# One load of x instead of two, and raw slots convolved with the normalisation folded into the band matrix

## What was changed

x is loaded once, unshifted, into `x` (named `raw`). For the first seven groups (14 slots) the input isn't normalised: for each slot a matrix `mix = near * gain + identity` is built, and the matmuls of the raw slot with it give x plus the convolution in PSUM; ScalarE copies it to x1, without an addition. What the mean would have taken off is the same for all channels of a token; three small matmuls (`moved_by`) work it out, and it is added to the last shift of the first two chunks. The other nine groups are normalised into `xn`, split into f16 parts, convolved and added to x as before. Since the slots are no longer shifted, each group takes the neighbouring column with matmuls of half the output partitions. The constants lie in one tensor, one band matrix of f32 is no longer loaded, the chunks lie differently by one slot, and the order of the instructions on each engine and of the stores is new. Its core:

```diff
-A_CHUNKS = ((0, 5), (5, 9), (9, 17), (17, 25), (25, 33))
+A_CHUNKS = ((0, 6), (6, 10), (10, 18), (18, 26), (26, 32))
 B_CHUNKS = ((0, 6), (6, 14), (14, 22), (22, 28), (28, 32))
 GROUP = 2
 N_OUT = len(B_CHUNKS)
@@ -32,13 +31,17 @@
 
 WARM = 40
 
-PIECES = ((0, 3),) + tuple((j, j + 2) for j in range(3, IN_SLOTS, 2))
 
 F32_GROUPS = 7
-SPLITS = ((14, 17), (17, 21), (21, 25), (25, 29), (29, 33))
+F32_SLOTS = GROUP * F32_GROUPS
+
+PIECES = ((0, 3),) + tuple((j, j + 2) for j in range(3, F32_SLOTS, 2))
+SPLITS = ((13, 17), (17, 21), (21, 25), (25, 29), (29, 32))
 SPLIT_LO = SPLITS[0][0]
 
-LOADS = ((0, 2), (2, A_CHUNKS[0][1])) + A_CHUNKS[1:]
+LOADS = ((0, 2), (2, 6), (6, 10), (10, 18), (18, 26), (26, 32))
+
+OWN_SHIFT = next(a for a, (lo, hi) in enumerate(A_CHUNKS) if hi > F32_SLOTS)
...
-            lo, hi = SPLITS[i]
-            for p in sorted({piece_of(j) for j in range(lo, hi)}):
-                wait_normalised(eng, p)
-
         def norm(eng, j):
 
-            eng.wait_ge(norm_ready, chunk_of(j) + 1)
-            eng.tensor_scalar(xin[:, j, :], xin[:, j, :], norm_gain[:, j:j + 1], norm_shift[:, j:j + 1], ALU.mult,
-                              ALU.add).then_inc(n_ready[piece_of(j)], 1)
+            eng.wait_ge(norm_ready, chunk_of(j) - OWN_SHIFT + 1)
+            eng.tensor_scalar(xn[:, j - SPLIT_LO, :], x[:, j, :], norm_gain[:, j:j + 1], norm_shift[:, j:j + 1],
+                              ALU.mult, ALU.add).then_inc(n_ready[split_of(j)], 1)
+
+        def mix_of(eng, j):
+
+            eng.wait_ge(in_gain_ready, chunk_of(j) + 1)
+            eng.wait_ge(cst_loaded, 16)
+            eng.scalar_tensor_tensor(mix[:, j, :], near, norm_gain[:, j:j + 1], identb, ALU.mult,
+                                     ALU.add).then_inc(mix_ready[piece_of(j)], 1)
+
+        def copy_group(eng, gr):
+            eng.wait_ge(conv_done, gr + 1)
+            eng.tensor_copy(x1[:, gr * GROUP:(gr + 1) * GROUP, :].rearrange("p w c -> p (w c)"),
+                           ps[:, BANK_CONV + gr % 2, :]).then_inc(x1_copied[gr], 1)
 
         def high(eng, i):
             lo, hi = SPLITS[i]
-            wait_split_normalised(eng, i)
-            eng.tensor_copy(nhi[:, lo - SPLIT_LO:hi - SPLIT_LO, :], xin[:, lo:hi, :]).then_inc(hi_ready[i], 1)
+            own = slice(lo - SPLIT_LO, hi - SPLIT_LO)
+            eng.wait_ge(n_ready[i], hi - lo)
+            eng.tensor_copy(nhi[:, own, :], xn[:, own, :]).then_inc(hi_ready[i], 1)
 
         def low(eng, i):
 
             lo, hi = SPLITS[i]
             own = slice(lo - SPLIT_LO, hi - SPLIT_LO)
-            wait_split_normalised(eng, i)
+            eng.wait_ge(n_ready[i], hi - lo)
             eng.wait_ge(hi_ready[i], 1)
-            eng.tensor_tensor(nlo[:, own, :], xin[:, lo:hi, :], nhi[:, own, :], ALU.subtract).then_inc(lo_ready[i], 1)
+            eng.tensor_tensor(nlo[:, own, :], xn[:, own, :], nhi[:, own, :], ALU.subtract).then_inc(lo_ready[i], 1)
 
         def width_of(b):
...
             def load_in(i):
                 lo, hi = LOADS[i]
-                sp.dma_start(xin[:, lo:hi, :], xin_d[:, lo:hi, :]).then_inc(xin_loaded[i], 16)
-
-            def load_out(b):
-                lo, hi = B_CHUNKS[b]
-                sp.dma_start(x1[:, lo:hi, :], x_d[:, lo:hi, :]).then_inc(x1_loaded[b], 16)
+                sp.dma_start(x[:, lo:hi, :], x_d[:, lo:hi, :]).then_inc(xin_loaded[i], 16)
 
 
             load_in(0)
             load_in(1)
-            sp.dma_start(bandf[:, :, :], bandf_d).then_inc(bandf_loaded, 16)
+            sp.dma_start(cst[:, :], cst_d).then_inc(cst_loaded, 16)
             load_in(2)
-            load_out(0)
             load_in(3)
+            sp.dma_start(weights[:, :], weights_d).then_inc(w_loaded, 16)
             load_in(4)
-            sp.dma_start(weights[:, :], weights_d).then_inc(w_loaded, 16)
-            load_out(1)
-            sp.dma_start(halves[:, :], halves_d).then_inc(halves_loaded, 16)
             sp.dma_start(band[:, :, :], band_d).then_inc(band_loaded, 16)
             load_in(5)
-            sp.dma_start(cst[:, :], cst_d).then_inc(cst_loaded, 16)
-            for b in range(2, N_OUT):
-                load_out(b)
 
             def store(b, half):
                 lo, hi = B_CHUNKS[b]
@@ -413,14 +417,14 @@
                 sp.wait_ge(hot_added[b], 1)
                 store(b, 0)
...
             def add_convolution(gr):
-                b = next(b for b in range(N_OUT) if gr in groups_of(b))
-                if gr == groups_of(b)[0]:
-                    v.wait_ge(x1_loaded[b], 16)
-                cols = x1[:, gr * GROUP:(gr + 1) * GROUP, :]
+                two = slice(gr * GROUP, (gr + 1) * GROUP)
                 v.wait_ge(conv_done, gr + 1)
-                v.tensor_tensor(cols, ps[:, BANK_CONV + gr % 2, :].rearrange("p (w c) -> p w c", w=GROUP), cols,
-                                ALU.add).then_inc(x1_done, 1)
+                v.tensor_tensor(x1[:, two, :], ps[:, BANK_CONV + gr % 2, :].rearrange("p (w c) -> p w c", w=GROUP),
+                                x[:, two, :], ALU.add).then_inc(x1_copied[gr], 1)
 
             def x1_statistics(gr):
-                v.wait_ge(x1_done, gr + 1)
+                v.wait_ge(x1_copied[gr], 1)
                 out_st.count(v.bn_stats(out_stat[:, gr * GROUP:(gr + 1) * GROUP, :].rearrange("p w n -> p (w n)"),
                                         x1[:, gr * GROUP:(gr + 1) * GROUP, :].rearrange("p w c -> p c w")))
                 out_stats_by[gr] = out_st.n
...
+            def moved_out():
+                v.wait_ge(moved_done, 1)
+                v.tensor_copy(moved[:, :], ps[:, BANK_Y, 0:F32_SLOTS]).then_inc(moved_read, 1)
...
             def out_gain(b):
                 cols = slice(*B_CHUNKS[b])
                 after("out_rstd", b)
                 ln.count(v.tensor_scalar(gain[:, cols], rstd[:, cols], 1.0, None, ALU.add))
-                v.scalar_tensor_tensor(shift[:, cols], out_stat[:, cols, 1], -1.0, rstd[:, cols], ALU.mult,
-                                       ALU.mult).then_inc(fin_ready, 1)
+                if B_CHUNKS[b][0] >= F32_SLOTS:
+                    v.scalar_tensor_tensor(shift[:, cols], out_stat[:, cols, 1], -1.0, rstd[:, cols], ALU.mult,
+                                           ALU.mult).then_inc(fin_ready, 1)
+                else:
+                    step(v.scalar_tensor_tensor(shift_raw[:, cols], out_stat[:, cols, 1], -1.0, rstd[:, cols],
+                                                ALU.mult, ALU.mult), "out_gain", b)
+
+            def out_offset(b):
+                cols = slice(*B_CHUNKS[b])
+                after("out_gain", b)
+                v.wait_ge(moved_read, 1)
+                v.tensor_tensor(shift[:, cols], shift_raw[:, cols], moved[:, cols], ALU.add).then_inc(fin_ready, 1)
 
             def marks(b):
                 lo, hi = B_CHUNKS[b]
...
             x_statistics(0, 0)
+            x_statistics(0, 4)
             x_statistics(0, 2)
-            x_statistics(0, 3)
             in_root_inverse(0)
             in_quotient(0)
             in_deviation(0)
             in_gain(0)
-            in_shift(0)
-            x_statistics(1, 5)
-            x_statistics(1, 7)
+            x_statistics(1, 8)
+            x_statistics(1, 6)
+            mix_of(v, 2)
+            mix_of(v, 1)
             in_root_inverse(1)
+            mix_of(v, 3)
             in_quotient(1)
-            norm(v, 0)
-            norm(v, 1)
+            mix_of(v, 4)
             in_deviation(1)
+            mix_of(v, 5)
             in_gain(1)
-            in_shift(1)
-            norm(v, 3)
-            norm(v, 6)
-            norm(v, 5)
-            norm(v, 7)
-            add_convolution(0)
-            x_statistics(2, 15)
-            x_statistics(2, 13)
-            x_statistics(2, 11)
-            x_statistics(2, 9)
-            add_convolution(1)
+            x_statistics(2, 16)
+            x_statistics(2, 14)
+            x_statistics(2, 12)
+            x_statistics(2, 10)
+            x1_statistics(0)
             in_root_inverse(2)
-            x_statistics(3, 23)
+            mix_of(v, 8)
             in_quotient(2)
-            x_statistics(3, 19)
             in_deviation(2)
-            x_statistics(3, 17)
...
+            def mix_of(eng, j):
+
+                eng.wait_ge(in_gain_ready, chunk_of(j) + 1)
+                eng.wait_ge(cst_loaded, 16)
+                mc.count(eng.tensor_scalar(mix[:, j, :], near, norm_gain[:, j:j + 1], None, ALU.mult))
+                mc.wait()
+                eng.tensor_tensor(mix[:, j, :], mix[:, j, :], identb, ALU.add).then_inc(mix_ready[piece_of(j)], 1)
...
-            norm(pool, 2)
+            mix_of(pool, 0)
+            mix_of(pool, 6)
+            mix_of(pool, 9)
             weights_rest()
-            norm(pool, 11)
+            mix_of(pool, 13)
             weights_last()
-            norm(pool, 13)
-            norm(pool, 12)
+            mix_of(pool, 10)
+            norm(pool, 16)
```

(212 more changed lines are left out.)

208 lines of the change are left out of this document (102 added, 106 removed).

## The computation

```python
def _ln_c(v, eps=1e-06):            # over the 256 channels
    return (v - mean(v, axis=1)) / sqrt(var(v, axis=1) + eps)

x = x + conv3x3(_ln_c(x))           # every tap is 1/9, one group for each channel, padding 1
t = tokens(x)                       # (8, 4096, 256)
n = (t - mean(t)) / sqrt(var(t) + 1e-5)
# ffn(n): 16-wide "which is the first column above 0.5" decodings of n, marks n[..., 0:3] > 0.5,
# then on 2 positions of 80 features, for each of two weight sets, three layers:
h = relu(relu(f @ W0.T + b0) @ W1.T + b1) @ W2.T + b2
# two results of h, rounded, become one-hot additions (of 2.0) to columns 64 to 87 of n, and a carry
t = t + ffn(n)
x = from_tokens(t)
```

## The kernel as it stood

| What | Value |
|---|---|
| time, median of 2 runs | 84.41 us |
| the profiled execution's own time | 83.2 us |
| its span, slowest core | 81.3 us (80.0 to 81.3 us) |
| TensorE matmul busy | 66.7 us, 82% |
| VectorE busy | 59.5 us, 73% |
| ScalarE busy | 56.2 us, 69% |
| GpSimd busy | 39.9 us, 49% |
| moved by DMA | 13.43 MB: read 9.15 MB, written 4.19 MB |
| mean granted TensorE clock | 0.968 on this core |

### Its profile

How to read it: one execution, slowest core, us unless ns; L and a number is a source line. 1 busy time by engine, 2 the same in 40 slices (tenths; PEclk the granted TensorE clock), 3 DMA queues, 4 the chain that set the end, 5 groups by cost and what they waited for, 6 DMA issues and landing times.

```text
span 81.3 us, 1341 instructions; the slowest of 8 cores (80.0 to 81.3 us)
## 1 busy us (share of the span) xinstructions
PE 66.7 (82%) x356; PEld 30.5 (38%) x356; DVE 59.5 (73%) x178; ACT 56.2 (69%) x117; POOL 39.9 (49%) x118
## 2 busy tenths in 40 slices
PE   4999969977271799599997999899999999999200
PEld 1344424413030343343335554346533645655100
DVE  1026778699999995989999999799899428310650
ACT  6000412002779994899999999998999999996300
POOL 7300200001571899702889238858578886048800
PEclk9999999999999956999999999999999999999995
DMA  0989999999999995000000000000007958996195
GB/s 7 244 193 264 292 361 338 313 328 323 315 336 325 333 320 204 4 0 8 0 0 8 0 0 0 0 0 0 8 0 218 271 174 235 263 292 170 47 261 143
DMA packets 10663, 13.43 MB, mean 165 GB/s; under 512 B 672, under 2 KB 9120, under 8 KB 10016
## 3 DMA queue, kind: packets, MB, share of 16 engines
q1 hardware_dynamic: 10656, 13.34, 53.5%
HBM read 9.15 MB, written 4.19 MB: 164 GB/s over the span
## 4 chain that ended last, share of the span: by engine, by line
PE 42%; DVE 19%; DMA 15%; ACT 7%; POOL 5%; issue 4%; SPq 3%; DVEq 0%; ACTq 0%; POOLq 0%
DMA xin<-xoff 15%; PE ps L1120 15%; PE ps L1076 7%; DVE in_stat L452 5%; PE ps L1130 5%; PE ps L1146 4%; PE ps L1109 4%; PE ps L1140 4%; ACT xin L897 3%; DVE x L462 2%; DVE out_stat L467 2%; PE ps L1081 2%; ACT nhi L903 2%; PE ps L1094 2%; SPq L379 2%
## 5 line engine op out<-in xcount | busy, mean ns | idle before, releaser
L1076 PE MATMUL ps<-xin,bandf 128*128 128x512 f32 x28 | 14.7, 671 | 6.1 <-DVE x L462 3.3
L1120 PE MATMUL ps<-h,wsb 128*128 128x384 f32 (+2 forms) x40 | 17.3, 530 | 0.0
L452 DVE BATCH_NORM_STATS2 in_stat<-xin 128x6 f32<-128x512 f32 x17 | 11.2, 687 | 5.3 <-DMA xin<-xoff 5.3
L897 ACT ACTIVATE xin<-xin,norm_shift,norm_gain 128x256 f32<-128x256 f32 x22 | 11.8, 589 | 2.9 <-DVE norm_shift L509 2.8
L913 ACT ACTIVATE x<-x,shift,gain 128x256 f32<-128x256 f32 x24 | 13.0, 598 | 0.0
L462 DVE TENSOR_TENSOR x<-ps,x 128x512 f32<-128x512 f32 x16 | 10.7, 676 | 1.4 <-PE ps L1076 1.4
L1056 PE MATMUL ps<-blank 128*128 128x512 bf16 x40 | 10.4, 427 | 1.2 <-DVE blank L436 1.2
L1076 PEld LDWEIGHTS ps<-xin,bandf 128*128 128x128 f32 x28 | 5.6, 210 | 14.6 <-issue 11.8
L467 DVE BATCH_NORM_STATS2 out_stat<-x 128x6 f32<-128x512 f32 x16 | 10.7, 688 | 0.0
L937 ACT ACTIVATE h<-ps 128x384 f32<-128x384 f32 (+2 forms) x20 | 9.9, 509 | 1.0 <-PE ps L1120 0.8
L930 ACT ACTIVATE h<-ps 128x384 f32<-128x384 f32 (+2 forms) x20 | 9.4, 512 | 0.0
(11 more groups left out here) (84 smaller groups left out, 104.5 us busy)
## 6 DMA issues: line engine op xcount, KB each, us to landing
xin<-xoff SPq DMA_DIRECT2D x3, 1024.0 KB, 15.0
x<-x SPq DMA_DIRECT2D x2, 1024.0 KB, 19.3
out<-x SPq DMA_DIRECT2D x4, 512.0 KB, 3.9
x<-x SPq DMA_DIRECT2D x2, 768.0 KB, 16.0
out<-x SPq DMA_DIRECT2D x4, 384.0 KB, 3.4
xin<-xoff SPq DMA_DIRECT2D x1, 512.0 KB, 6.7
x<-x SPq DMA_DIRECT2D x1, 512.0 KB, 21.2
out<-x SPq DMA_DIRECT2D x2, 256.0 KB, 2.3
```

The lines of the kernel that those rows point to most:

```text
L452: in_st.count(v.bn_stats(in_stat[:, j:j + 2, :].rearrange("p w n -> p (w n)"), xin[:, j:j + 2, :].rearrange("p w c -> p c w")))
L897: eng.activation(xin[:, j, :], xin[:, j, :], ACT.Identity, bias=norm_shift[:, j:j + 1], scale=norm_gain[:, j:j + 1]).then_inc(n_ready[piec ...
L1076: ins = pe.matmul(bank, bandf[:, i, :], xin[:, k + i:k + i + GROUP, :], start=i == 0, stop=i == 1)
L1120: pe.matmul(ps[:, BANK_L2 + q % 2, 0:width_of(b)], w2[:, 0:MAIN], h1[:, q, 0:width_of(b)], start=True, stop=True).then_inc(l2_done, 1)
```

## Measured

The kernel now needs 2.3% less time.

The changed kernel takes 81.56 us (median of 11 runs, 81.27 to 81.66) beside 84.04 us for the kernel before on the same chip (10 runs, 83.06 to 84.9). The ratio is 0.9767, with a 95% interval of 0.9732 to 0.9801: faster by 2.3%, and by 2.0 to 2.7% within the interval. Every ratio in this document leaves out runs in which some cores had a lower granted clock and a longer span than the rest; such runs are in the median of 84.04 us, which is why the ratio here is nearer to 1 than the quotient of the medians, and they were six of the ten runs of the experiment that moves seven copies to VectorE.

A forecast was written before the change was run, and what follows sets the result against it. Bound up to 27 us by the load, then VectorE; afterwards TensorE and ScalarE nearly full. 84.4 - 2.8 (earlier TensorE run) + 0.5 (mixed groups) + 0.2 (ScalarE copies) = 82.3 us, range 80.0 to 85.3 us.

The forecast's parts named there:

- a gain of 2.8 us from the load and VectorE: Stage up to 27 us: less load ahead of the third slice and fewer VectorE additions start TensorE's long run 2.8 us earlier.
- the third slice of x: Load, slice in at 15.6 us before: 651 KB less ahead of it, at 320 GB/s about 2 us earlier.
- TensorE's long run: TensorE's nearly full stretch after 27 us, up to 76 us: claimed to begin some 2.8 us earlier.
- The clock was put at nothing: TensorE's granted clock: the prediction's sum has no term for it.
- the half matmuls would run in pairs: TensorE convolutions: half matmuls should overlap in pairs, as four of 512 columns in separate quarters took 1.00 us together.
- The price of a mixed group: TensorE: 4 x 0.56 = 2.2 us against 2.0 us for two passes of 512; 0.5 us on two groups.
- A split group: TensorE: two full and four half matmuls, halves in pairs; no extra cost in the sum.
- The way to 88.4 us: TensorE: pairs do not overlap, 6.1 us more less 2.1 us, 88.4 us; slower by over 2% had chance 0.18.
- VectorE's relief: VectorE behind the third slice: three additions of 0.68 us go, four band matrices of 0.8 to 1.6 us come in.
- the 0.8 to 1.6 us of the prediction: VectorE: four band matrices cost 0.8 us if time follows the elements, 1.6 us at most.

## Looking back

### Why the prediction was right, and which step was not

The prediction was 82.3 us and faster by over 2% as the likeliest case; it came out at 81.56 us and 2.3%. The time was right; two steps under it were not, and that the sum came so near is luck: a gain of 2.8 us from the load and VectorE was too large, and a gain of 1.45 us from the clock was missing.

**The main cause of the measured gain is that TensorE no longer stands idle between 17 and 27 us, so that its clock no longer falls to half on the slowest core.** With nothing but 22 matmuls on zeros put into these gaps, the kernel before took 0.9813 of its time (0.9771 to 0.9854); the whole change took 0.9767. On the slowest profiled core the two convolution groups at 27 us, with the granted clock at 0.66 in 28 to 33 us, took 5.37 us, and 3.67 us at full clock. The rest is what the halved load brings: with the second load left out and its gaps filled, the kernel before took 0.9739 (0.9682 to 0.9795), the same as the changed kernel within the intervals; with the load left out and the gaps as they were it took 0.9864 (0.9784 to 0.9943). The Trainium skill, "TensorE: Matmul & The Clock Gate", in the section "HAM oscillation — how this bites in real kernels", describes this pattern: waits, there for a DMA, between bursts of matmuls put the clock back to half rate. The traces here agree in that: before the fall TensorE was busy for 4.9 of 10 us on that core, and with the gaps filled none of 32 core spans had a mean clock below 0.975. They don't say which core falls: another core of the same execution stood idle for 3.5 us at once, longer than any gap on the slowest core, and kept its clock.

- **That the third slice of x (eight slots) would come about 2 us earlier, by bytes ahead of it: right in kind, too small.** Its statistics began at 12.1 us and not at 15.6 us, 3.5 us earlier; why by so much more isn't shown.
- **That TensorE's long run would then begin some 2.8 us earlier than 27 us: this step failed.** It took TensorE to wait for VectorE in the changed kernel as well. The earlier load alone brought little: with the second load left out, cores of the kernel before whose clock did not fall ended 0.6 us earlier (79.5 us against 80.1 us). In the changed kernel TensorE goes straight from its matmuls on zeros into the mixed groups at 12.9 us and does not pause until 31.9 us (a mixed group is two raw slots multiplied with their matrices `mix`, a split group one in two f16 parts). The transposes of the first features start at 31.4 us instead of 32.2 us, 0.8 us earlier, with one split group of 1.09 us more already done. With the 27 half matmuls of the mixed groups left out they start at 29.3 us, which shows that the mixed groups are the bound there. A group costs 2.42 us instead of 1.71 us (four records that start 0.43 us apart), and this is paid on seven groups, some 5.0 us, not on the two that the prediction counted.
- **The clock was put at nothing, without a reason.** The prediction pointed at the piece of the chain in which two groups take 5.37 us, priced a group at 2.0 us, and did not ask where the rest came from, while the clock row of the profile's page fell to 5 and 6 tenths in just these slices. Filling the gaps took 1.45 us off the slowest core (81.9 us to 80.45 us).
- **That the half matmuls would run in pairs: right.** The two halves start within 0.01 us of each other and both have ended 0.58 us later, where one full matmul of the same width takes 0.63 us. The Trainium skill, in the same page's section "Part 3: Packing small matmuls — row/col tiling", says that small matmuls in different parts of the array run at the same time, and this trace agrees. The price of a mixed group was put at 2.2 us and measured 2.42 us, that of the two passes that it replaces at 2.0 us and measured 1.71 us. A split group, put at no extra cost, went from 0.86 us to 0.97 us (0.43 us for the two full matmuls, 0.33 and 0.21 us for the two pairs of halves), 1.0 us for nine. The way to 88.4 us, that the pairs do not overlap, did not occur.
- **That VectorE's relief is worth something: right, and needed.** With the seven copies on VectorE instead of ScalarE the changed kernel took 1.0072 of the time before, 3.1% more than with them on ScalarE. Adding x on TensorE, by the identity in the matrix, leaves a plain copy out of PSUM, which this kernel gives to ScalarE. A band matrix took VectorE 0.34 us, so four take 1.35 us, within the 0.8 to 1.6 us of the prediction. ScalarE was busy for 56.2 us in both kernels.

So TensorE's work became unbroken: slices and matrices come early enough, the dearer matmuls fill the gaps that were there, and the clock that no longer falls is most of the gain.

One bound of the changed kernel is new. On its slowest core the 40 matmuls on zeros run until 12.9 us, while the matrices of the first group are ready at 10.4 us. The same 40 matmuls took 10.2 to 11.8 us on the eight cores of this execution, and the spans follow: the core that began its first mixed group at 11.5 us ended at 78.5 us, the one that began at 12.9 us ended at 79.9 us, and on every core 67.0 to 67.2 us lie between that start and the end. So the core with the slowest start sets the time.

What stays open: by the two intervals, the mixed matmuls and new orders together may bring about 0.4% or cost about 0.9% beside the kernel before with half the load and filled gaps. No run has the changed kernel with fewer matmuls on zeros, so what that would bring, and what the clock would then do, isn't shown.

### What to carry to other kernels

Where TensorE's row shows gaps and the clock row dips behind them, price the dip before anything else: fill the gaps with idle matmuls once, and see what the clock alone is worth. A kernel timed by its slowest core pays for a fall of the clock that hits only some cores, so look at all cores, not at the median one. An engine's order that is written for one load order breaks with another: with the second load put back and the weights moved behind more of x, a weight conversion ahead of the first copy held TensorE for 3.8 us, and the changed kernel took 1.0544 of the time before. And what was free before a change may not be free after it: the matmuls on zeros ahead of the work cost nothing where TensorE stood idle later anyway, and in the changed kernel they set the start of the slowest core.

### What the runs showed of the hardware that was not expected

The same program met the fall of the clock at different places on different cores of one execution: in the profiled run of the kernel before, cores 1 to 4 had a granted clock of 0.66 to 0.67 in 23 to 28 us and ended at 80.1 to 80.2 us, cores 6 and 7 had 0.66 and 0.76 in 28 to 33 us (core 7 also 0.56 in the window before) and both ended at 81.3 us, and cores 0 and 5 had 1.00 in both. In the first case TensorE still had idle time to give (3.63 us for a group, on core 3, with 0.15 us of idle time left behind it); in the second the groups stood ahead of the first features. The idle time doesn't tell which core falls: from 18 to 28 us TensorE was busy for 4.9 us on core 6, whose clock fell, and for 4.95 us and 4.2 us on cores 0 and 5, whose clock did not, and the longest gap was 2.2 us on core 6 and 3.5 us on core 5. The half matmuls cost as much as full ones of the same number of columns (0.58 beside 0.63 us): running in pairs is all that they save.
